# Edge features of the last graph layer made one edge stage earlier, and index columns copied two groups ahead

## The chip, the cores and the metric

The kernel runs on one core of a Trainium2 chip. The metric is the device time of one execution, in microseconds (us); lower is better. Engines are named as in the profile: PE is TensorE's matmul, PEld its weight load, DVE is VectorE, ACT is ScalarE, POOL is GpSimd, SP is SyncE (here it only issues DMAs).

## The reference

Four graph layers over 50,000 nodes and 50,000 edges, with 128 features. Every layer gathers a row per edge by `src`, makes a message, sums the messages by `dst` (sorted), and normalises `x + result`. The third and the last layer are

```
L2: out = segment_sum((x * node_vec1)[src], dst) * node_vec1_n2
L3: ef  = relu(edge_attr_64 @ We1 + be1) @ We2 + be2
    ef  = ef * sigmoid(edge_weight[:, None] @ Wt + bt)
    msg = relu(concat(x[src], ef) @ Wn1 + bn1) @ Wn2 + bn2
    out = segment_sum(msg, dst) + x
```

`ef`, the edge features of the last layer, depends on inputs and weights alone, and not on `x`. All of it is float32.

## The kernel before, in words

Edges and nodes are padded to R = 50,176 rows, 392 tiles of 128. An order stage and an index stage come first. Then each layer has an edge stage, which writes sums to DRAM, and a node stage, which reads them and writes the new `x`. Layers 0 and 1 use `edge_stage`; layers 2 and 3 (the third and the last) use `group_stage`, which takes 4 tiles (512 edges) as one group: 98 groups. A barrier of all engines stands between stages. Everything before the third edge stage, and the node stages, are as they are in both kernels but for constants.

In `group_stage` each engine runs its own loop over groups (`walk_groups`), in which the first three and the last turns are written out and the rest is a hardware loop; a turn is 2 groups. Within a step the order of the work is fixed by the code, the engines meet only in semaphores:

- POOL (L1207 to L1217) issues four indirect DMAs a group, each gathering 128 rows of `x` by `idx` into `gathered`, which holds two groups. It waits for `indexed` (the index columns are there) and for the place of two groups ago to be free: in the third stage by `consumed` (PE has multiplied that tile), in the last by `turned`.
- ACT copies the index columns (`copy_indices`, L1264) in the same step as the group, into one of two buffers, after the gathers of two groups ago have landed. In the third stage its step is copy_indices(g), empty(g-1) (sums out of PSUM, L1292), take_out(g-2) (L1300). In the last it is copy_indices(g), features(g) (relu, L1272, and sigmoid, L1275), empty(g-3), relu_message(g-2) (L1283).
- PE in the third stage: add_up(g) (a blank product, four products of gathered rows with one-hot matrices, L1372, a blank product, L1375), finish(g-1) (four transposes, L1389). In the last: features(g) (`p_e1`, L1333), finish(g-4) (L1387), turn(g-1) (L1325), features2(g-1) (`p_e2`, L1340), add_up(g-3), multiply(g-2) (L1349 to L1351). A float32 product is two instructions on PE.
- DVE in the third stage: make_hot(g) (L1424), join(g-1) (L1435, L1438). In the last: take_out(g-4), copy_turned(g-1), make_hot(g-2), weigh(g-1) (the edge features `ef`, L1456), join(g-3).
- SP in the third stage: store(g-3) (L1239). In the last: load_features(g) (64 rows of raw edge attributes, L1226, and the edge weight spread over 128 partitions, L1228), store(g-5). A closing store (L1252) ends both.

Of the kernel before, what the change touches and what calls it, by code (L numbers as in the profile page):

```python
# [12 lines left out]
P = 128  # L13
# [91 lines left out]
class Group:  # L105


    def __init__(self, i, k, unroll):
        self.i, self.k, self.unroll = i, k, unroll
        self.n = i * unroll + k  # L110
        self.b = k % 2
        self.slot = k % unroll
        self.round = i + k // unroll
        self.real = not isinstance(i, int) or 0 <= self.n < GROUPS
# [210 lines left out]
def constants_stage(nc, c, A):  # L325

    with ExitStack() as ctx:
# [3 lines left out]
        def sb(name, shape, dt=FP32):  # L331
# [25 lines left out]
            (c.cols[:, 2:3], A["L3_gnn_Wt"]),  # L357
            (c.cols[:, 3:4], A["L3_gnn_bt"]),
# [3 lines left out]
        with nc.Block() as block:  # L362
            @block.sync
            def _(sp):
                sp.wait_ge(padded, 2)
# [20 lines left out]
            @block.vector  # L386
            def _(dve):
                dve.memset(c.we9[:, :], 0.0).then_inc(padded, 1)
                dve.memset(c.we1[:, :], 0.0).then_inc(padded, 1)
                dve.memset(c.ones[:, :], 1.0)  # L390
# [769 lines left out]
def group_stage(nc, c, layer, A, rows_in, sums):  # L1160
# [3 lines left out]
    with ExitStack() as ctx:  # L1164
# [6 lines left out]
        idx = sb("idx", [P, 2, QUAD], I32)  # L1171
# [6 lines left out]
        p_out = [ps(f"p_out{j}", [P, QUAD, D]) for j in range(2)]  # L1178
        if layer == 3:
            xT = sb("xT", [P, 2, QUAD, P])  # L1180
            msg = sb("msg", [P, 2, QUAD, D])
            raw = sb("raw", [P, 2, SPAN])
            weight = sb("weight", [P, 2, SPAN])
            h1 = sb("h1", [P, 2, SPAN])
            tw = sb("tw", [P, 2, SPAN])
            ef = sb("ef", [P, 2, QUAD, P])
            p_T = ps("p_T", [P, QUAD, P])
            p_z = ps("p_z", [P, QUAD, D])
            p_e1 = ps("p_e1", [P, SPAN])
            p_e2 = ps("p_e2", [P, SPAN])  # L1190
        (indexed, consumed, hot, scaled, summed, emptied, fixed, carried, finished, ready, passed, passed_act,
         turned, copied, product, message, e_h1, e_relu, e_tw, e_done, e_ef, cleared_carry, padded) = sems(
            nc, ctx, L, "indexed", "consumed", "hot", "scaled", "summed", "emptied", "fixed", "carried", "finished",
            "ready", "passed", "passed_act", "turned", "copied", "product", "message", "e_h1", "e_relu", "e_tw",
            "e_done", "e_ef", "cleared_carry", "padded")
        got = c.got
        stored = Ring(nc, f"{L}_stored", 2)
        drained = nc.alloc_semaphore(f"{L}_drained")
        if layer == 3:
            raw_in = Ring(nc, f"{L}_raw_in", 2)  # L1200
            weight_in = Ring(nc, f"{L}_weight_in", 2)

        with nc.Block() as block:
            @block.gpsimd
            def _(pool):
                def step(g):
                    wait(pool, indexed, g.n + 1)  # L1207
                    for k in range(QUAD):
                        if layer == 2:
                            wait(pool, consumed, (g.n - 2) * QUAD + k + 1)  # L1210
                        else:
                            wait(pool, turned, g.n - 1)
                        pool.sem_inc(passed, 1)
                        pool.indirect_dma_start(gathered[:, g.b, k, :], None, rows_in,  # L1214
                                                bass.IndirectOffsetOnAxis(ap=idx[:, g.b, k:k + 1], axis=0))\
                            .then_inc(got[g.b * QUAD + k], 16)
                walk_groups(pool, step)  # L1217

            @block.sync
            def _(sp):  # L1220
                def load_features(g):
# [5 lines left out]
                    wait(sp, e_tw, g.n - 1)  # L1227
                    sp.dma_start(weight[:, g.b, :], A["weight"][cols].partition_broadcast(P))\  # L1228
                        .then_inc(weight_in[g.b], 16)

                def store(g):
# [6 lines left out]
                    wait(sp, stored[last.b], 16 * last.round + 16)  # L1238
# [3 lines left out]
                if layer == 3:  # L1242
# [3 lines left out]
                def step(g):  # L1246
                    if layer == 3:
                        load_features(g)
                    store(g.back(5 if layer == 3 else 3))
                walk_groups(sp, step, 5 if layer == 3 else 3)  # L1250
# [3 lines left out]
                for b in (0, 1):  # L1254
                    sp.wait_ge(stored[b], 16 * (GROUPS // 2))

            @block.scalar
            def _(act):
                def copy_indices(g):
                    if not g.real:  # L1260
                        return
                    for k in range(QUAD):
                        wait(act, got[g.b * QUAD + k], got.base[g.b * QUAD + k] + 16 * g.round)
                    act.copy(idx[:, g.b, :], c.src[:, g.tiles()]).then_inc(indexed, 1)  # L1264

                def features(g):
                    if not g.real:
# [5 lines left out]
                    act.wait_ge(weight_in[g.b], 16 * g.round + 16)  # L1273
                    wait(act, e_ef, g.n - 1)
                    act.activation(tw[:, g.b, :], weight[:, g.b, :], ACT.Sigmoid, scale=c.cols[:, 2:3],  # L1275
                                   bias=c.cols[:, 3:4]).then_inc(e_tw, 1)
# [18 lines left out]
                def take_out(g):  # L1295
# [3 lines left out]
                    wait(act, stored[g.b], 16 * g.round)  # L1299
                    act.copy(out[:, g.b, :, :], p_out[g.b][:, :, :]).then_inc(ready, 1)  # L1300

                if layer == 3:
# [5 lines left out]
                    walk_groups(act, step, 3)  # L1308
                else:
                    def step(g):  # L1310
                        copy_indices(g)
                        empty(g.back(1))
                        take_out(g.back(2))
                    walk_groups(act, step, 2)

            @block.tensor
            def _(pe):
                def turn(g):
# [3 lines left out]
                    for k in range(QUAD):  # L1322
                        s = g.b * QUAD + k
                        pe.wait_ge(got[s], got.base[s] + 16 * g.round + 16)
# [3 lines left out]
                def features(g):  # L1328
                    if not g.real:
                        return  # L1330
                    pe.wait_ge(raw_in[g.b], 16 * g.round + 16)
                    wait(pe, e_relu, g.n)
                    pe.matmul(p_e1[:, :], c.we1[:, :], raw[:, g.b, :], start=True, stop=True).then_inc(e_h1, 1)  # L1333
# [8 lines left out]
                def multiply(g):  # L1342
# [4 lines left out]
                    pe.wait_ge(e_ef, g.n + 1)  # L1347
# [6 lines left out]
                def add_up(g):  # L1354
# [11 lines left out]
                    for k in range(QUAD):  # L1366
                        if layer == 2:
                            s = g.b * QUAD + k
                            pe.wait_ge(got[s], got.base[s] + 16 * g.round + 16)
# [22 lines left out]
                if layer == 3:  # L1392
                    def step(g):
                        features(g)
                        finish(g.back(4))
                        turn(g.back(1))
                        features2(g.back(1))
                        add_up(g.back(3))
                        multiply(g.back(2))
                    walk_groups(pe, step, 4)  # L1400
                else:
                    def step(g):
                        add_up(g)
                        finish(g.back(1))
                    walk_groups(pe, step, 1)

            @block.vector
            def _(dve):
                if layer == 3:
                    dve.memset(raw[:, :, :], 0.0).then_inc(padded, 1)  # L1410
# [37 lines left out]
                def weigh(g):  # L1448
# [6 lines left out]
                    wait(dve, product, g.n - 1)  # L1455
# [3 lines left out]
                def take_out(g):  # L1459
# [3 lines left out]
                    wait(dve, stored[g.b], 16 * g.round)  # L1463
                    dve.tensor_copy(out[:, g.b, :, :], p_out[g.b][:, :, :]).then_inc(ready, 1)

                if layer == 3:
                    def step(g):
# [3 lines left out]
                        weigh(g.back(1))  # L1471
                        join(g.back(3))
                    walk_groups(dve, step, 4)
                else:
# [3 lines left out]
                    walk_groups(dve, step, 1)  # L1478
# [316 lines left out]
class Constants:  # L1795


    def __init__(self, nc, ctx):
# [22 lines left out]
        self.cols = sb("cols", [P, 4])  # L1821
# [35 lines left out]
def program(nc, A, out):  # L1857
    with ExitStack() as ctx:
        c = Constants(nc, ctx)
        sums = nc.dram_tensor("sums", [DUMP + R + P, AUG], FP32).ap()  # L1860
        tight = nc.dram_tensor("tight", [R + SPAN + P, D], FP32).ap()
# [8 lines left out]
        for layer in range(4):  # L1870
# [4 lines left out]
            else:  # L1875
                group_stage(nc, c, layer, S, x, tight)
# [54 lines left out]
```

## Time and profile before

| | us |
|---|---|
| median of 3 runs (4085.55 to 4090.62) | 4087.72 |
| the profiled execution | 4084.55 |
| its span, first to last instruction | 4083.0 |
| busy: PE | 3482.5 (85%) |
| busy: DVE | 3023.4 (74%) |
| busy: ACT | 2098.3 (51%) |
| busy: POOL | 1926.9 (47%) |

Times of the trace count from the start of the span. The third edge stage runs from about 2269 to 2787, its node stage to 3126, the last edge stage to 3787 and the last node stage to the end. POOL's busy time is the time in which it writes the descriptors of its DMAs. The granted clock is TensorE's, as a share of 2.4 GHz (0.50 is 1.2 GHz).

### The profile page before, as it was taken

How to read it: one execution, taken by the hardware profiler on the slowest of the kernel's cores; microseconds unless marked ns; L12 is line 12 of the kernel's file. 1: busy time of each engine (PE TensorE's matmuls, PEld its weight loads, DVE VectorE, ACT ScalarE, POOL GpSimd, SP SyncE). 2: the span in 40 equal slices, each digit the busy share in tenths (PEclk: the TensorE clock that was granted, in tenths of full speed). 3: DMA queues.
4: the chain of work that ended last, by engine and by line, in shares of the span. 5: the costliest groups of instructions: out<-in, count | busy, mean ns of one | idle time of the engine just before them, and what ended most of it. 6: DMA issues, size and time to landing. Idle time of an engine off the chain costs nothing. (4 is left out here: it accounts for less than half of the span.)

```text
span 4083.0 us, 110554 instructions
## 1 busy us (share of the span) xinstructions
PE 3482.5 (85%) x18958; PEld 2525.8 (62%) x18959; DVE 3023.4 (74%) x12216; ACT 2098.3 (51%) x6178; POOL 1926.9 (47%) x2461
## 2 busy tenths in 40 slices
PE   1399998999899999999888667776666999999898
PEld 1288887888555555555555445554554777877554
DVE  5799997888799999999777332326996444444798
ACT  0033333777677777777566322223554444443566
POOL 0177775222344444444233577773333555555333
PEclk9999999999999999999999676665555999999999
DMA  5154545777322222222599333336775444444787
GB/s 189 31 112 110 112 110 126 217 213 213 105 57 57 57 57 57 57 57 57 154 292 293 111 100 102 102 99 193 235 237 164 144 138 141 144 139 128 240 276 247
DMA packets 492583, 578.81 MB, mean 142 GB/s; under 512 B 83616, under 2 KB 340774, under 8 KB 492184
## 3 DMA queue, kind: packets, MB, share of 16 engines
q0 software_dynamic: 94080, 233.17, 21.9%
q1 hardware_dynamic: 341982, 242.10, 19.9%
q10 hardware_dynamic: 56448, 102.79, 6.8%
q14 instruction: 53, 0.43, 0.0%
q8 instruction: 20, 0.33, 0.0%
HBM read 370.46 MB, written 222.91 MB: 145 GB/s over the span
## 5 line engine op out<-in xcount | busy, mean ns | idle before, releaser
L1214 POOL DMA_INDIRECT group_gathered<-rows,group_idx x784 | 740.7, 945 | 446.8 <-ACT group_idx L1264 214.3
L996 PE MATMUL edge_p_z<-w,edge_xT 128*128 128x512 f32 x1568 | 752.4, 601 | 0.0
L1094 DVE SCALAR_TENSOR_TENSOR edge_pick<-edge_p_z,is_rel,edge_pick 128x128 f32<-128x128 f32 x2352 | 642.7, 344 | 23.5 <-issue 13.3
L811 POOL DMA_INDIRECT edge_gathered<-rows,edge_idx x392 | 375.0, 957 | 493.7 <-PE edge_p_T L974 476.4
L1661 PEld LDWEIGHTS node_p_y<-node_sumrows,node_place 128*128 128x128 f32 x2352 | 372.0, 239 | 370.0 <-issue 186.4
L1661 PE MATMUL node_p_y<-node_sumrows,node_place 128*128 128x128 f32 x2352 | 433.6, 340 | 191.4 <-DVE node_place L1699 128.7
L1019 PEld LDWEIGHTS edge_p_sum<-edge_msg,edge_one_hot 128*128 128x128 f32 x3136 | 440.4, 191 | 194.4 <-DVE edge_msg L1104 84.5
L811 POOL DMA_INDIRECT edge_gathered<-in_x_aug,edge_idx x392 | 370.4, 945 | 298.0 <-ACT edge_idx L795 199.6
L1019 PE MATMUL edge_p_sum<-edge_msg,edge_one_hot 128*128 128x132 f32 (+1 forms) x3136 | 481.6, 277 | 2.8 <-DVE edge_acc L1121 2.8
L1292 ACT COPY group_totals<-group_p_acc 128x512 f32<-128x512 f32 x196 | 114.7, 585 | 600.6 <-PE group_p_acc L1375 598.1
L996 PEld LDWEIGHTS edge_p_z<-w,edge_xT 128*128 128x128 f32 x1568 | 258.2, 190 | 210.3 <-DVE edge_pick L1094 187.2
L1372 PE MATMUL group_p_acc<-group_one_hot,group_gathered 128*128 128x128 f32 x784 | 239.4, 419 | 139.7 <-DMA group_gathered<-rows,group_idx 138.2
L1593 ACT ACTIVATE node_out<-node_y,node_shift,node_rstd 128x128 f32<-128x128 f32 x784 | 322.7, 482 | 61.9 <-DVE node_shift L1770 60.3
L1549 POOL DMA_DIRECT2D node_x<-rows x294 | 157.8, 537 | 393.0 <-DVE node_y L1729 127.6
L1435 DVE TENSOR_SCALAR group_totals<-group_carry,joins,group_totals 128x1 f32<-128x1 f32 x196 | 53.5, 273 | 389.7 <-ACT group_totals L1292 389.7
L1372 PEld LDWEIGHTS group_p_acc<-group_one_hot,group_gathered 128*128 128x128 f32 x784 | 179.5, 280 | 213.6 <-issue 199.9
L931 ACT ACTIVATE edge_pick<-edge_p_z,is_rel 128x128 f32<-128x128 f32 x784 | 244.8, 363 | 127.6 <-PE edge_p_z L996 58.0
L1593 ACT ACTIVATE node_out<-node_p_y,node_shift,node_rstd 128x128 f32<-128x128 f32 x784 | 293.6, 454 | 29.5 <-DVE node_shift L1770 24.1
L1699 DVE TENSOR_TENSOR node_place<-ramp,node_of 128x512 f32<-128x512 f32 x392 | 268.4, 685 | 21.6 <-PEq L87 13.6
L920 ACT ACTIVATE edge_one_hot<-edge_away,inv_cols,minus_inv 128x256 f32<-128x256 f32 x392 | 235.3, 600 | 79.6 <-ACT edge_away L916 76.6
L974 PE MATMUL edge_p_T<-ident,edge_gathered 128*128 128x128 f32 x784 | 231.4, 295 | 47.2 <-DMA edge_gathered<-in_x_aug,edge_idx 23.6
L1121 DVE SCALAR_TENSOR_TENSOR edge_acc<-edge_out,goes_on,edge_p_sum 128x132 f32<-128x132 f32 (+1 forms) x784 | 269.2, 343 | 2.2 <-issue 0.3
(234 smaller groups left out, 7398.5 us busy)
## 6 DMA issues: line engine op xcount, KB each, us to landing
rows<-node_out ACTq DMA_DIRECT2D x294, 256.0 KB, 3.1
node_x<-rows POOLq DMA_DIRECT2D x294, 256.0 KB, 4.0
tight<-group_out SPq DMA_DIRECT2D x196, 256.0 KB, 2.1
node_sumrows<-tight SPq DMA_DIRECT2D x588, 64.0 KB, 3.5
sums<-edge_out SPq DMA_DIRECT2D x392, 66.0 KB
node_x<-in_x_aug POOLq DMA_DIRECT2D x98, 264.0 KB, 3.1
sums<-edge_out SPq DMA_DIRECT2D x392, 64.0 KB
group_weight<-by_dst_weight SPq DMA_DIRECT2D x98, 256.0 KB, 3.5
```

The costliest lines, as they stand in the source:

```text
L811: pool.indirect_dma_start(gathered[:, t.slot, :], None, rows_in, bass.IndirectOffsetOnAxis(ap=idx[:, t.slot:t.slot + 1], axis=0))\
L920: act.activation(one_hot[:, t.j, :], away[:, t.b, :], ACT.Relu, bias=c.inv[:, t.col()], scale=c.minus_inv[:, t.col()]).then_inc(hot, 1)
L931: ins = act.activation(pick[:, r, t.b, :], p_z[t.b][:, r, :], ACT.Copy, scale=c.is_rel[:, bass.ds(t.n, 1), r])
L996: ins = pe.matmul(p_z[t.b][:, rels, :], x, c.w1[:, rels, :], start=True, stop=True)
L1019: ins = pe.matmul(p_sum[t.slot % n_sum][:, half, :], one_hot[:, t.j, half * P:half * P + P], rows, start=True, stop=True)
L1094: dve.scalar_tensor_tensor(pick[:, r % 2, j, :], p_z[j][:, r, :], c.is_rel[:, bass.ds(t.n, 1), r], pick[:, r % 2, j, :], ALU.mult, ALU.add ...
L1121: dve.scalar_tensor_tensor(acc[:, 0:wide], out[:, t.slot, 0:wide], c.goes_on[:, t.col()], p_sum[t.slot % n_sum][:, 1, :], ALU.mult, ALU.ad ...
L1214: pool.indirect_dma_start(gathered[:, g.b, k, :], None, rows_in, bass.IndirectOffsetOnAxis(ap=idx[:, g.b, k:k + 1], axis=0))\
L1372: ins = pe.matmul(p_acc[g.b][:, cols], rows, one_hot[:, g.b, k, :], start=False, stop=False)
L1593: ins = act.activation(out[:, s, k, :], src, ACT.Identity, bias=shift[:, s, k:k + 1], scale=rstd[:, s, k:k + 1])
L1661: ins = pe.matmul(p_y[s][:, k, :], place[:, g.b, k, :], sumrows[:, s, k, :], start=k == 0, stop=layer == 2 and k == QUAD - 1)
L1699: dve.tensor_tensor(place[:, g.b, :, :], c.ramp[:, None, 0:P].to_broadcast([P, QUAD, P]), c.node_of[:, g.tiles()][:, :, None].to_broadcast ...
```

## The change

The edge features of the last layer are made in the third edge stage, stored to a DRAM tensor `features_at` of 128 x R (256 KB a group), and loaded in the last. The spread weight is gone: the weight is one more row of `raw`, and a third product (`p_tw`, with a matrix `wt` of rows Wt and bt) makes the argument of the sigmoid in PSUM. Index columns are copied two groups ahead into four buffers, and a turn of the loops in `group_stage` is 4 groups on every engine. Cut to its core:

```diff
-        idx = sb("idx", [P, 2, QUAD], I32)
+        idx = sb("idx", [P, 4, QUAD], I32)
+        if layer == 2:
+            raw, h1, tw = ... ; p_e1, p_e2, p_tw = ...
...
-                walk_groups(pool, step)
+                walk_groups(pool, step, unroll=4)
...  # SyncE
+                def load_raw(g):
+                    wait(sp, e_h1, g.n - 1)
+                    sp.sem_inc(passed_sp, 1)
+                    sp.dma_start(raw[0:ER, g.b, :], A["raw64"][:, cols]).then_inc(raw_in[g.b], 16)
+                    sp.dma_start(raw[ER:ER + 1, g.b, :], A["weight"][cols]).then_inc(raw_in[g.b], 16)
+                def store_features(g):
+                    sp.wait_ge(e_ef, g.n + 1)
+                    sp.sem_inc(passed_sp, 1)
+                    sp.dma_start(features_at[:, bass.ds(g.n * SPAN, SPAN)], ef[:, g.b, ...]).then_inc(ef_out[g.b], 16)
+                def load_features(g):
+                    wait(sp, product, g.n - 1)
+                    sp.sem_inc(passed_sp, 1)
+                    sp.dma_start(ef[:, g.b, ...], features_at[:, bass.ds(g.n * SPAN, SPAN)]).then_inc(ef_in[g.b], 16)
                 def step(g):
+                    if layer == 2:
+                        load_raw(g)
+                        store_features(g.back(2))
+                        store(g.back(3))
+                    else:
                         load_features(g)
+                        store(g.back(5))
...  # ScalarE
-                        wait(act, got[...], got.base[...] + 16 * g.round)
-                    act.copy(idx[:, g.b, :], c.src[:, g.tiles()]).then_inc(indexed, 1)
+                        wait(act, got[...], got.base[...] + 16 * (g.pair - 1))
+                    act.copy(idx[:, g.slot, :], c.src[:, g.tiles()]).then_inc(indexed, 1)
-                    act.activation(tw[:, g.b, :], weight[:, g.b, :], ACT.Sigmoid, scale=..., bias=...).then_inc(e_tw, 1)
+                    act.activation(tw[:, g.b, :], p_tw[:, :], ACT.Sigmoid).then_inc(e_tw, 1)
+                copy_indices(Group(0, 0, 4)); copy_indices(Group(0, 1, 4))
                 if layer == 3:
-                        copy_indices(g)
-                        features(g)
+                        copy_indices(g.back(-2))
                         empty(g.back(3))
                         relu_message(g.back(2))
                 else:
-                        copy_indices(g)
+                        copy_indices(g.back(-2))
+                        features(g)
                         empty(g.back(1))
                         take_out(g.back(2))
...  # TensorE
                 def features(g):
+                    wait(pe, e_tw, g.n)
+                    pe.matmul(p_e1[:, :], c.we1[:, :], raw[:, g.b, :], start=True, stop=True)
+                    pe.matmul(p_tw[:, :], c.wt[:, :], raw[:, g.b, :], start=True, stop=True).then_inc(e_h1, 1)
                 def multiply(g):
-                    pe.wait_ge(e_ef, g.n + 1)
+                    pe.wait_ge(ef_in[g.b], 16 * g.pair + 16)
                 if layer == 3:
-                        features(g)
                         finish(g.back(4)); turn(g.back(1))
-                        features2(g.back(1))
                         add_up(g.back(3)); multiply(g.back(2))
                 else:
+                        features(g)
                         add_up(g)
+                        features2(g.back(1))
                         finish(g.back(1))
...  # VectorE
-                if layer == 3:
-                    dve.memset(raw[:, :, :], 0.0).then_inc(padded, 1)
+                if layer == 2:
+                    dve.memset(raw[:, :, :], 1.0).then_inc(padded, 1)
-                    wait(dve, product, g.n - 1)          # weigh
+                    wait(dve, ef_out[g.b], 16 * g.pair)
                 if layer == 3:
                         take_out(g.back(4)); copy_turned(g.back(1)); make_hot(g.back(2))
-                        weigh(g.back(1))
                         join(g.back(3))
                 else:
                         make_hot(g)
                         join(g.back(1))
+                        weigh(g.back(1))
```

`g.pair` is the number of earlier groups with the same buffer of two.

## Rows read from the trace of the kernel before

**Rows 1.** Windows: busy time of each engine (instructions), granted clock, DMA share, GB/s.

```profile
2269.00:2787.00 518.00, 366.76 (x1372) 265.92 (x1372) 152.00 (x586) 121.90 (x292) 370.90 (x392) 0.66 0.32 99
...
3126.00:3787.00 661.00, 642.47 (x4214) 510.61 (x4214) 314.51 (x885) 263.92 (x490) 369.85 (x392) 0.98 0.46 136
...
2340.00:2360.00 20.00, 12.66 (x54) 9.03 (x54) 6.08 (x23) 4.31 (x13) 14.88 (x16) 0.83 0.34 105
...
3145.00:3150.00 5.00, 5.00 (x25) 4.32 (x24) 0.75 (x1) 0.92 (x3) 0.26 (x1) 0.63 0.05 14
```

**Rows 2.** Waits of the stretch 3200 to 3700: total us, times, longest us.

```profile
POOL group_gathered L1214 <- ACT group_idx L1264: 135.5, 76, 3.3
```

**Rows 3.** Line 1214 over the whole trace: duration ns min/median/max.

```profile
L1214 POOL DMA_INDIRECT group_gathered<-rows,group_idx x784: 938/944/1065, 2269.4 to 3765.3; - x196
```

**Rows 4.** Timeline: first gather and its use, last gather and closing store, third edge stage.

```profile
2269.42 1.00 POOL L1214 DMA_INDIRECT group_gathered<-rows,group_idx  x1 [19.41 <-ACT group_idx L1264]
...
2272.03 0.77 PE L1372 MATMUL group_p_acc<-group_one_hot,group_gathered 128*128 128x128 f32 x2 [2.14 <-DMA group_gathered<-rows,group_idx]
...
2775.50 0.94 POOL L1214 DMA_INDIRECT group_gathered<-rows,group_idx  x1 [0.30 <-issue]
...
2784.48 0.33 SPq L1252 DMA_DIRECT2D tight<-zeros  x1
```

**Rows 5.** Timeline: first and last gather of the last edge stage.

```profile
3126.71 1.00 POOL L1214 DMA_INDIRECT group_gathered<-rows,group_idx  x1 [21.54 <-ACT group_idx L1264]
...
3765.31 0.94 POOL L1214 DMA_INDIRECT group_gathered<-rows,group_idx  x1 [0.30 <-issue]
```

**Rows 6.** Timeline of the last edge stage: start us, duration us, engine, line, operation [idle before].

```profile
3450.14 1.02 PE L1340 MATMUL group_p_e<-group_h,we 128*128 128x512 f32 x2
...
3451.00 0.38 PE L1362 MATMUL group_p_acc<-blank 128*128 128x512 bf16 x1
...
3451.97 0.73 DVE L1456 SCALAR_TENSOR_TENSOR group_ef<-group_p_e,cols,group_tw 128x512 f32<-128x512 f32 x1
...
3452.53 0.58 ACT L1292 COPY group_totals<-group_p_acc 128x512 f32<-128x512 f32 x1 [2.12 <-PE group_p_acc L1375]
...
3453.24 0.27 DVE L1435 TENSOR_SCALAR group_totals<-group_carry,joins,group_totals 128x1 f32<-128x1 f32 x1 [0.54 <-ACT group_totals L1292]
...
3454.32 1.02 PE L1333 MATMUL group_p_e<-group_raw,we 128*128 128x512 f32 x2
...
3455.18 1.05 PE L1387 MATMUL group_p_out<-wn,group_totals 128*128 128x128 f32 x8
...
3455.46 0.69 ACT L1272 ACTIVATE group_h<-group_p_e,cols 128x512 f32<-128x512 f32 x1 [0.20 <-PE group_p_e L1333]
...
3456.05 0.80 ACT L1275 ACTIVATE group_tw<-group_weight,cols 128x512 f32<-128x512 f32 x1
...
3456.15 0.94 POOL L1214 DMA_INDIRECT group_gathered<-rows,group_idx  x1 [1.72 <-ACT group_idx L1264]
```

**Rows 7.** Timeline of the last edge stage's end.

```profile
3773.42 1.05 PE L1387 MATMUL group_p_out<-wn,group_totals 128*128 128x128 f32 x8
...
3777.63 1.05 PE L1387 MATMUL group_p_out<-wn,group_totals 128*128 128x128 f32 x8
...
3784.17 0.33 SPq L1252 DMA_DIRECT2D tight<-zeros  x1
```

**Rows 8.** DMA issues of the page: queue, count, KB each, median us to landing.

```profile
group_weight<-by_dst_weight SPq DMA_DIRECT2D x98, 256.0 KB, 3.5
```

**Rows 9.** Timeline of the last edge stage's start: a product at the lower clock.

```profile
3143.12 1.92 PE L1340 MATMUL group_p_e<-group_h,we 128*128 128x512 f32 x2
...
3144.83 0.63 PE L1349 MATMUL group_p_z<-wn1a,group_xT 128*128 128x128 f32 x2
```

**Rows 10.** Timeline of SyncE's queue in the last edge stage.

```profile
3457.24 0.35 SPq L1239 DMA_DIRECT2D tight<-group_out  x1
...
3458.13 0.51 SPq L1226 DMA_DIRECT2D group_raw<-by_dst_raw  x1
```

More of the change, by code:

```diff
@@ L364, in _ @@
             def _(sp):
[L365 removed]
+                sp.wait_ge(padded, 3)
                 for dst, src in loads:
@@ L1155, in _, with group_stage @@
                 dve.nop().then_inc(ended, 1)
-def group_stage(nc, c, layer, A, rows_in, sums):
+def group_stage(nc, c, layer, A, rows_in, sums, features_at):
     L = f"group{layer}"
@@ L1178, in group_stage @@
         p_out = [ps(f"p_out{j}", [P, QUAD, D]) for j in range(2)]
+        ef = sb("ef", [P, 2, QUAD, P])
+        if layer == 2:
+            raw = sb("raw", [P, 2, SPAN])
+            h1 = sb("h1", [P, 2, SPAN])
+            tw = sb("tw", [P, 2, SPAN])
+            p_e1 = ps("p_e1", [P, SPAN])
+            p_e2 = ps("p_e2", [P, SPAN])
+            p_tw = ps("p_tw", [P, SPAN])
         if layer == 3:
@@ L1181, in group_stage @@
             msg = sb("msg", [P, 2, QUAD, D])
[L1182 to L1186, printed above, removed]
             p_T = ps("p_T", [P, QUAD, P])
             p_z = ps("p_z", [P, QUAD, D])
-            p_e1 = ps("p_e1", [P, SPAN])
-            p_e2 = ps("p_e2", [P, SPAN])
         (indexed, consumed, hot, scaled, summed, emptied, fixed, carried, finished, ready, passed, passed_act,
-         turned, copied, product, message, e_h1, e_relu, e_tw, e_done, e_ef, cleared_carry, padded) = sems(
+         turned, copied, product, message, e_h1, e_relu, e_tw, e_done, e_ef, cleared_carry, padded, passed_sp) = sems(
             nc, ctx, L, "indexed", "consumed", "hot", "scaled", "summed", "emptied", "fixed", "carried", "finished",
             "ready", "passed", "passed_act", "turned", "copied", "product", "message", "e_h1", "e_relu", "e_tw",
-            "e_done", "e_ef", "cleared_carry", "padded")
+            "e_done", "e_ef", "cleared_carry", "padded", "passed_sp")
         got = c.got
@@ L1225, in load_features @@
                     wait(sp, e_h1, g.n - 1)
+                    sp.sem_inc(passed_sp, 1)
                     sp.dma_start(raw[0:ER, g.b, :], A["raw64"][:, cols]).then_inc(raw_in[g.b], 16)
-                    wait(sp, e_tw, g.n - 1)
-                    sp.dma_start(weight[:, g.b, :], A["weight"][cols].partition_broadcast(P))\
-                        .then_inc(weight_in[g.b], 16)
+                    sp.dma_start(raw[ER:ER + 1, g.b, :], A["weight"][cols]).then_inc(raw_in[g.b], 16)
+                def store_features(g):
+                    if not g.real:
+                        return
+                    sp.wait_ge(e_ef, g.n + 1)
+                    sp.sem_inc(passed_sp, 1)
+                    sp.dma_start(features_at[:, bass.ds(g.n * SPAN, SPAN)],
+                                 ef[:, g.b, :, :].rearrange("c k p -> c (k p)")).then_inc(ef_out[g.b], 16)
+                def load_features(g):
+                    if not g.real:
+                        return
+                    wait(sp, product, g.n - 1)
+                    sp.sem_inc(passed_sp, 1)
+                    sp.dma_start(ef[:, g.b, :, :].rearrange("c k p -> c (k p)"),
+                                 features_at[:, bass.ds(g.n * SPAN, SPAN)]).then_inc(ef_in[g.b], 16)
                 def store(g):
@@ L1237, in store @@
                     last = g.back(1)
-                    wait(sp, stored[last.b], 16 * last.round + 16)
+                    wait(sp, stored[last.b], 16 * last.pair + 16)
                     sp.dma_start(sums[bass.ds(row, SPAN), :].rearrange("(p k) d -> p k d", k=QUAD),
                                  out[:, g.b, :, :]).then_inc(stored[g.b], 16)
-                if layer == 3:
+                if layer == 2:
                     sp.wait_ge(c.raw64_ready, 16)
@@ L1246, in step @@
                 def step(g):
-                    if layer == 3:
+                    if layer == 2:
+                        load_raw(g)
+                        store_features(g.back(2))
+                        store(g.back(3))
+                    else:
                         load_features(g)
-                    store(g.back(5 if layer == 3 else 3))
-                walk_groups(sp, step, 5 if layer == 3 else 3)
+                        store(g.back(5))
+                walk_groups(sp, step, 5 if layer == 3 else 3, unroll=4)
                 row = sp.value_load(c.group_row[0:1, GROUPS:GROUPS + 1], min_val=0, max_val=R + SPAN)
@@ L1262, in copy_indices @@
                     for k in range(QUAD):
-                        wait(act, got[g.b * QUAD + k], got.base[g.b * QUAD + k] + 16 * g.round)
-                    act.copy(idx[:, g.b, :], c.src[:, g.tiles()]).then_inc(indexed, 1)
+                        wait(act, got[g.b * QUAD + k], got.base[g.b * QUAD + k] + 16 * (g.pair - 1))
+                    act.copy(idx[:, g.slot, :], c.src[:, g.tiles()]).then_inc(indexed, 1)
                 def features(g):
@@ L1323, in turn @@
                         s = g.b * QUAD + k
-                        pe.wait_ge(got[s], got.base[s] + 16 * g.round + 16)
+                        pe.wait_ge(got[s], got.base[s] + 16 * g.pair + 16)
                         ins = pe.transpose(p_T[:, k, :], gathered[:, g.b, k, :], c.ident[:, :])
@@ L1330, in features @@
                         return
-                    pe.wait_ge(raw_in[g.b], 16 * g.round + 16)
+                    pe.wait_ge(raw_in[g.b], 32 * g.pair + 32)
                     wait(pe, e_relu, g.n)
-                    pe.matmul(p_e1[:, :], c.we1[:, :], raw[:, g.b, :], start=True, stop=True).then_inc(e_h1, 1)
+                    wait(pe, e_tw, g.n)
+                    pe.matmul(p_e1[:, :], c.we1[:, :], raw[:, g.b, :], start=True, stop=True)
+                    pe.matmul(p_tw[:, :], c.wt[:, :], raw[:, g.b, :], start=True, stop=True).then_inc(e_h1, 1)
                 def features2(g):
@@ L1368, in add_up @@
                             s = g.b * QUAD + k
-                            pe.wait_ge(got[s], got.base[s] + 16 * g.round + 16)
+                            pe.wait_ge(got[s], got.base[s] + 16 * g.pair + 16)
                         rows = gathered[:, g.b, k, :] if layer == 2 else msg[:, g.b, k, :]
@@ L1462, in take_out @@
                     dve.wait_ge(finished, g.n + 1)
-                    wait(dve, stored[g.b], 16 * g.round)
+                    wait(dve, stored[g.b], 16 * g.pair)
                     dve.tensor_copy(out[:, g.b, :, :], p_out[g.b][:, :, :]).then_inc(ready, 1)
@@ L1470, in step @@
                         make_hot(g.back(2))
-                        weigh(g.back(1))
                         join(g.back(3))
-                    walk_groups(dve, step, 4)
+                    walk_groups(dve, step, 4, unroll=4)
                 else:
@@ L1477, in step @@
                         join(g.back(1))
-                    walk_groups(dve, step, 1)
+                        weigh(g.back(1))
+                    walk_groups(dve, step, 1, unroll=4)
 def node_stage(nc, c, layer, rows_in, rows_out, sums):
```

39 lines of the change are left out of this document (22 added, 17 removed).

## The prediction, made before the changed kernel ran

> **What bounds the kernel now.** The change touches two stages, so I read the windows first, one for each stage [rows 1]. In the last edge stage PE is busy 642.47 of 661 us at a granted clock of 0.98 while POOL is busy 369.85 us: PE is the bound. In the third edge stage it is the other way round: PE has 366.76 of 518 us, at a mean clock of 0.66, and POOL 370.90 us. The waits of the last stage say that POOL stands still there for its index columns, 135.5 us in 76 waits [rows 2], which costs nothing as long as PE is the bound.
>
> Then the length of one gather: 944 ns in the median, 1065 at most [rows 3], and the idle time between two with nothing to wait for is 0.30 us (last gather of [rows 4]). So four gathers cannot go faster than 4 x 1.244 = 4.98 us a group. This is the floor of both stages. The third stage starts 391 gathers in 2775.50 - 2269.42 = 506.1 us, 5.18 us a group [rows 4], so it is 0.2 above it. The last stage needs 3765.31 - 3126.71 = 638.6 us, 6.53 a group [rows 5].
>
> **The last stage, part by part.** PE loses two products of 512 columns. The timeline prices one: it starts at 3450.14, the next work at 3451.00 (0.86 us), and the other from 3454.32 to 3455.18 is 0.86 too [rows 6]. That gives 6.53 - 1.72 = 4.81 us a group. The end of the stage gives it another way: once features and turn have run out, the period is 3777.63 - 3773.42 = 4.21 us [rows 7]; the turn adds four passes at the spacing of the eight of finish (1.05 us in all, 0.11 apart, [rows 6]), about 0.5, so 4.7. Both are under 4.98. ACT loses relu and sigmoid (0.69 and 0.80), DVE one pass of 0.73 [rows 6]; neither was late. PE stops being the bound and POOL takes its place, if its index columns are there: the copy then stood behind the ACT work of its own step, and the gather started 1.72 us late [rows 6]; two groups ahead it is done at least one step before it is asked for. The other wait of the gather, `turned` of two groups ago, has room: a first gather is used 2.6 us after its issue starts (2269.42 to 2272.03, [rows 4]), and POOL needs 5 us for the group between.
>
> What is added: the load of `ef`, 256 KB from SP's queue after multiply(g-2), wanted two steps (about 8 us) later. The nearest row is the spread weight, 256 KB in 3.5 us [rows 8]. Hidden. SP issues one DMA less. If that cover were gone it would cost what exceeds 8 us.
>
> The period I take is 5.03 us, the floor and a little for loop ends; bounds 4.98 and 5.2. 97.75 x 5.03 = 492 us from first to last gather. Before it, the stage starts at the low clock: PE needs twice its time for a few groups (a product is 3144.83 - 3143.12 = 1.71 us there, [rows 9]) until the clock rises, as it did when PE ran without a gap at 3145 to 3150 [rows 1]; 4 us for that, between 0 and 10. From the last gather to the closing store it was 3784.17 - 3765.31 = 18.9 us [rows 5, 7], less one product, 18.0. Sum 514 against 3784.17 - 3126.71 = 657.5: **-143.5 us**, between -153 and -125.
>
> **The third stage.** PE gains three products: 3 x 0.86 = 2.58 us at the full clock. What it has already is twelve passes at 0.11 and two blank products of about 0.22, 1.8 us; together 4.3 to 4.4, under the floor. At the low clock it would be twice that, 8.7. Which clock holds is the largest risk. At 2340 to 2360 it was 0.83, with PE busy 12.66 of 20 us and only 1.8 us of full-clock work in 5.2 [rows 1]; at 3145 to 3150 it rose under work without a gap. With 4.35 in 5.1, and no gap at all as long as the clock is low, I take it as high but for the first groups. The Trainium skill ("TensorE: Matmul & The Clock Gate", section "HAM oscillation — how this bites in real kernels") warns that an engine which waits for data between batches of matmuls can fall back to the slow clock again and again; the clock of 0.66 in this stage before agrees with that. By it the stage would be the second rival below.
>
> Three chains run round the engines, and each must be under 4.98 us.
> First, features(g) to ACT to join to finish(g-1) to features(g+1), because ACT now does relu and sigmoid ahead of empty(g-1), and PE's finish(g-1) waits for DVE's join(g-1) behind that. Start of the product to start of relu is 3455.46 - 3454.32 = 1.14, and 0.86 for the second product; relu to the next ACT start 3456.05 - 3455.46 = 0.59; sigmoid 0.6 (0.8 at most, its duration before); empty to join 3453.24 - 3452.53 = 0.71 [rows 6]; join 0.27 and its handover, 0.35; four transposes, 0.44. Sum 4.69, or 4.9.
> Second, weigh stands on DVE ahead of the next make_hot: it delays the one-hot matrices by 0.73 us after a product that ends well before them; an estimate of 4.4 to 4.7 a group, from the same rows.
> Third, SP: load_raw(g+1) is queued behind the store of ef(g-2), which waits for weigh(g-2), and behind the store of sums. From the second product 1.14, weigh 0.73 [rows 6], handover 0.2, two issues at up to 3458.13 - 3457.24 = 0.89 each [rows 10], landing 2.6 to 3.5 ([rows 4, 8]); then PE's two products 1.72 and add_up 1.5. That is 9.7 to 10.7 us for two steps, 4.85 to 5.35 a group. This one may show.
>
> What is removed: the late index copy, the 0.2 us over the floor. What is added in transfers: 128 KB of raw, 2 KB of weight and 256 KB out. The last stage moved 384 KB more than the third did, and its DMA engines were busy 0.46 x 6.53 = 3.0 us a group against 0.32 x 5.18 = 1.7 [rows 1]; so about 3 us in 5.1, a share of 0.6, no bound.
>
> I take 5.08 us (bounds 4.98 and 5.35): 97.75 x 5.08 = 496.6. The start costs 5 us more (0 to 12: raw must land before the first add_up, two products of 1.71, a low clock), the end 3 more than the 2784.48 - 2775.50 = 9.0 it was, for a last product and a last store. Sum 513.6 against 515.1 [rows 4]: **-1.5 us**, between -15 and +37.
>
> In the node stages and everything before nothing changes; the first node stage may load an ACT table once, the last edge stage once less.
>
> **Sum.** -143.5 - 1.5 = -145 us. The profiled execution took 4084.55 us (span 4083.0), so 3939.5; the median of the runs lies 3.2 us over it, most of it their scatter, and I say 3941.
>
> **Rivals.**
> 1. The chains of the third stage are late by more than my sums (SP's above all): 5.35 to 6.1 us a group, middle 5.7, is +61 us: 4002. For it: three chains within 6% of the floor. Against: gathers may run almost two groups ahead, so single delays are absorbed.
> 2. Slower than before: PE stays at 1.2 GHz in the third stage. Place: the six added passes. Price: 8.7 instead of 5.08 us, 97.75 x 3.6 = +352, time 4293. It decides from a period of 5.18 + 145/98 = 6.6 us on, about half the stage at the low clock. For it: 0.66 before. Against: at that clock PE has no gap, and work without a gap raised the clock [rows 1].
> 3. The last stage does not reach the gathers' pace, as the index columns or the ef load are late, or PE and its handovers need 5.5: +46, 3987. Against: the 4.21 us at the end, with all handovers in it [rows 7].
> 4. Now that POOL sets the pace twice, anything that slows its descriptor writing counts. If every gather took the longest row, 1.065, it would be 0.48 us a group and +47 in each stage, 4035. Against: 944 in the median in both stages, beside DVE's work [rows 3]. The Trainium skill ("SBUF — State Buffer", section "SBUF: two separate sides") says that a VectorE copy in its two-port mode locks GpSimd out of a shared port while it writes descriptors, and tells of a DMA of 620 ns that became 3100. By it the gathers beside one-hot building would be several times longer; the rows show nothing of the kind.
>
> **How the numbers follow.** Forecast 62% (own range 3917 to 3968), rival 1 22%, rival 3 7%, rival 2 4%, rival 4 1%, anything else 4%. The low end is both stages at the floor with no loss at their starts: 4084.6 - 153 - 15 = 3917. Upward the range goes to 4002, the middle of rival 1, which leaves out its other half, rivals 2 and 4 and the rest, about 2 in 10. About 0.2% (8 us) is what a measurement here can tell from no change: faster 0.95, same 0.01, slower 0.04.
>
> **What would show it.** In the profile after: POOL's gathers 1.24 us apart in both stages with no wait for index columns; PE's clock near 1.0 in the third stage; 98 groups from first to last gather in about 497 and 492 us; PE with gaps in the last stage. A wait of PE for raw, or of finish for join, in most groups would be rival 1; a clock at 0.5 rival 2. The forecast is wrong if the gathers of either stage are more than 5.4 us a group apart.

## The result, and the profile after

The changed kernel takes 4041.32 us in the median of four runs (4021.68 to 4050.42) against 4088.22 us before (4085.55 to 4090.62): a ratio of 0.9879, interval 0.984 to 0.9918. It is faster by 47 us, and I had forecast 147, with a range that ended at 4002. The sign was right, the size a third of what was forecast.

The profiled execution took 4046.25 us. The windows of the two stages, in the same stretches as before [rows 1] (busy time of PE, PEld, DVE, ACT, POOL, granted clock, DMA share, GB/s):

```profile
2269.00:2787.00 518.00, 465.91 (x1956) 259.62 (x1955) 213.22 (x678) 219.46 (x487) 365.77 (x387) 0.99 0.53 171
...
3126.00:3787.00 661.00, 545.72 (x3963) 491.48 (x3964) 271.48 (x911) 143.50 (x341) 386.30 (x421) 0.92 0.42 132
```

The third stage, whose clock was 0.66, now runs at 0.99, as forecast. The last stage fell from 0.98 to 0.92: PE now has gaps, and some of its time at the lower level. The second window still holds 41 us of the last node stage, since the stage ends earlier; over the stage alone, 3132 to 3746, the clock is 0.93.

First and last gather and closing store of each stage (timeline), which answer to [rows 4, 5] and the last of [rows 7]:

```profile
2262.25 1.00 POOL L1219 DMA_INDIRECT group_gathered<-rows,group_idx  x1 [19.59 <-ACT group_idx L1290]
...
2777.05 0.95 POOL L1219 DMA_INDIRECT group_gathered<-rows,group_idx  x1 [0.30 <-issue]
...
2791.64 0.34 SPq L1276 DMA_DIRECT2D tight<-zeros  x1
...
3132.38 0.99 POOL L1219 DMA_INDIRECT group_gathered<-rows,group_idx  x1 [21.80 <-ACT group_idx L1290]
...
3720.43 0.94 POOL L1219 DMA_INDIRECT group_gathered<-rows,group_idx  x1 [0.30 <-issue]
...
3745.58 0.34 SPq L1276 DMA_DIRECT2D tight<-zeros  x1
```

| us | before | forecast | after |
|---|---|---|---|
| third stage, first to last gather (a group) | 506.1 (5.18) | 496.6 (5.08) | 514.8 (5.27) |
| third stage, first gather to closing store | 515.1 | 513.6 | 529.4 |
| last stage, first to last gather (a group) | 638.6 (6.53) | 492 (5.03) | 588.1 (6.02) |
| last stage, first gather to closing store | 657.5 | 514 | 613.2 |

The last stage gained 44 us and not 143.5, the third lost 14 and did not gain 1.5. That is 115 us; what lies before, between and after the stages came out 8 us shorter than in the profile before, which leaves the 107 us between 3939.5 and 4046.25.

Where the last stage waits (stretch 3200 to 3700: total us, times, longest), first the engines, then SyncE's queue:

```profile
DVE group_out L1492 <- DMA tight<-group_out: 258.7, 75, 5.1
...
POOL group_gathered L1219 <- PE group_p_T L1351: 101.1, 50, 3.7
...
SPq L1247 <- PE group_p_z L1379: 360.8, 82, 7.1
```

The index columns are out of it, as forecast: where [rows 2] had 135.5 us in 76 waits there is now one such wait, at the stage's start. In their place DVE waits for a store of sums to land, and SyncE for PE's multiply. The timeline shows how they hang together:

```profile
3303.60 0.38 PE L1379 MATMUL group_p_z<-bias_all,ones 128*128 128x512 bf16 x1
...
3304.22 0.34 SPq L1248 DMA_DIRECT2D group_ef<-features_at  x1
...
3305.27 0.35 SPq L1259 DMA_DIRECT2D tight<-group_out  x1
...
3307.86 0.69 DVE L1492 COPY group_out<-group_p_out 128x512 f32<-128x512 f32 x1 [4.57 <-DMA tight<-group_out]
...
3308.47 0.68 DVE L1474 COPY group_xT<-group_p_T 128x512 f32<-128x512 f32 x1
...
3309.07 0.86 DVE L1449 TENSOR_SCALAR group_one_hot<-ramp,near_cols 128x128 f32<-128x128 f32 x4
...
3309.85 0.27 DVE L1463 TENSOR_SCALAR group_totals<-group_carry,joins,group_totals 128x1 f32<-128x1 f32 x1
...
3310.17 1.16 PE L1415 MATMUL group_p_out<-wn,group_totals 128*128 128x128 f32 x8 [1.54 <-DVE group_totals L1463]
...
3314.71 0.38 PE L1379 MATMUL group_p_z<-bias_all,ones 128*128 128x512 bf16 x1
```

multiply(g-2) comes to its last product (3303.60); only then does SyncE load the features of g (3304.22), and only behind that does it store the sums of g-5 (3305.27). The store lands at about 3307.8. take_out(g-3) on DVE waits for it, as `out` has two buffers; copy_turned, make_hot and join stand behind take_out; finish(g-2) on PE waits for join; and the multiply of two steps later ends this round (3314.71). That is 11.1 us for two groups, 5.55 a group, at the full clock.

In the kernel before, the loads ahead of the store waited for PE's product and ACT's sigmoid of two groups ago (`e_h1`, `e_tw`), which come early in the steps of PE and ACT. So SyncE reached its store before the sums were there (it waited for take_out, 303 us in 77 waits of 3200 to 3700), and the store went out 0.86 us after its take_out began (here to the store at 3457.24 of [rows 10]):

```profile
3456.38 0.69 DVE L1464 COPY group_out<-group_p_out 128x512 f32<-128x512 f32 x1 [2.58 <-PE group_p_out L1387]
```

take_out waited there for PE's product alone (186.6 us in 76 waits of 3200 to 3700), never for the store.

The round shown is one of the shorter ones. From 3162.65 on, the stage has 47 rounds from one multiply to the second after it. In 27 of them the clock is 1.00 throughout, and they take 5.75 us a group in the median; the other 20 have a spell at the lower clock and take 6.65. One of each, as windows:

```profile
3348.20:3359.59 11.39, 9.84 (x81) 8.91 (x78) 4.91 (x18) 2.53 (x6) 7.55 (x9) 1.00 0.45 138
...
3422.06:3435.41 13.35, 11.12 (x80) 10.44 (x78) 4.99 (x16) 2.53 (x6) 7.48 (x9) 0.87 0.38 118
```

So at the full clock the late store costs some 0.7 us a group over the gathers' pace of 5.0, and the rounds with the lower clock, four in ten, take 0.9 more.

In the third stage, SyncE again (waits of 2200 to 2900, then the timeline):

```profile
PEld group_p_e L1360 <- DMA group_raw<-by_dst_weight: 62.7, 64, 15.5
PE group_p_e L1360 <- DMA group_raw<-by_dst_weight: 62.0, 75, 14.6
```

```profile
2465.35 0.49 SPq L1232 DMA_DIRECT2D group_raw<-by_dst_raw  x1
...
2465.94 0.42 SPq L1233 DMA_DIRECT2D group_raw<-by_dst_weight  x1
...
2468.30 0.35 SPq L1240 DMA_DIRECT2D features_at<-group_ef  x1
2468.47 0.30 PEld L1360 LDWEIGHTS group_p_e<-group_raw,we 128*128 128x128 f32 x2 [0.94 <-DMA group_raw<-by_dst_weight]
...
2469.76 0.33 SPq L1259 DMA_DIRECT2D tight<-group_out  x1
...
2470.36 0.49 SPq L1232 DMA_DIRECT2D group_raw<-by_dst_raw  x1
```

features(g) starts when the raw rows and the weight row land, 2.5 us after the second was issued (2465.94 to 2468.47). The next raw rows are issued at 2470.36, behind the features' store, which waited for DVE (2468.30), and the store of sums (2469.76). This is the third chain of the prediction.

### The profile page after: what moved, and what is told of

It reads as the page before. It is cut to its first block and busy times, and to the rows that moved or that the text cites. A ratio compares the mean times of both kernels' runs of the same rounds, so it can differ in the third digit from the quotient of the medians.

```text
span 4044.4 us, 110663 instructions
## 1 busy us (share of the span) xinstructions
PE 3448.9 (85%) x19154; PEld 2478.3 (61%) x19155; DVE 3010.4 (74%) x12217; ACT 2061.0 (51%) x6178; POOL 1928.4 (48%) x2461
## 5 line engine op out<-in xcount | busy, mean ns | idle before, releaser
L1492 DVE COPY group_out<-group_p_out 128x512 f32<-128x512 f32 x98 | 67.8, 691 | 315.9 <-DMA tight<-group_out 293.2
L1727 DVE TENSOR_TENSOR node_place<-ramp,node_of 128x512 f32<-128x512 f32 x392 | 268.3, 685 | 21.4 <-PEq L87 14.6
L1609 ACT ACTIVATE node_std<-node_moments,eps 128x4 f32<-128x4 f32 x392 | 116.6, 297 | 286.4 <-ACT node_out L1621 177.5
```

Source lines behind the costliest of these rows:

```text
L1727: dve.tensor_tensor(place[:, g.b, :, :], c.ramp[:, None, 0:P].to_broadcast([P, QUAD, P]), c.node_of[:, g.tiles()][:, :, None].to_broadcast ...
```

## The experiments

Each was run beside the kernel before, on the same chip as it, in two series; the median of the kernel before was 4084.7 us in the first and 4087.7 in the second (four buffers, turns alone, index columns undone). "First to last gather" is read as above.

**Stores one group earlier in the last stage.**

```diff
                         load_features(g)
-                        store(g.back(5))
+                        store(g.back(4))
```

> Edit: in the last edge stage SyncE stores the sums of group g-4 instead of g-5 behind the load of features g. Theory S (SyncE's queue: the store stands behind a load that waits for multiply(g-2), so DVE's take_out waits for it to land): the DVE wait for the store (293 us in 85 waits) falls under 30 us, first to last gather of the last stage goes from 588 to about 500 us, total near 3955 us (changed kernel 4041). Rival C (the clock falls in PE's gaps and the slow passes hold everything up; the store is only a bystander): the last stage stays above 570 us, total above 4020. Rival D (traffic of the feature loads): as C.

Measured: 3946.41 us (3944.38 to 3949.23), ratio 0.9661 (0.9645 to 0.9677). One number in the order of SyncE's work is worth 95 us. Gathers, a window and DVE's wait in the last stage:

```profile
3139.39 0.99 POOL L1219 DMA_INDIRECT group_gathered<-rows,group_idx  x1 [21.51 <-ACT group_idx L1290]
...
3628.90 0.94 POOL L1219 DMA_INDIRECT group_gathered<-rows,group_idx  x1 [0.30 <-issue]
...
3200.00:3580.00 380.00, 367.32 (x2963) 341.52 (x2963) 192.50 (x608) 98.24 (x228) 287.42 (x304) 1.00 0.52 157
...
DVE group_out L1492 <- PE group_p_out L1415: 124.2, 76, 1.8
```

489.5 us from first to last gather (before the edit 588.1), 5.01 us a group: the pace of POOL. take_out waits for PE's product and no longer for the store. The clock is 1.00 in a window in which the changed kernel had 0.94. Theory S holds. Rival C falls: the low clock was a consequence of the gaps.

**Four buffers for the loaded features.** The load then waits for an older multiply; SyncE's order and the traffic stay.

```diff
-        ef = sb("ef", [P, 2, QUAD, P])
+        ef = sb("ef", [P, 2 if layer == 2 else 4, QUAD, P])
...
-                    wait(sp, product, g.n - 1)
+                    wait(sp, product, g.n - 3)
```

> Changed kernel with four buffers for the loaded features in the last stage, so that SyncE's load of group g waits for multiply(g-4) and not for multiply(g-2); the order of SyncE's work stays (load g, store g-5), and so does the traffic. Theory S (what hurts is that the store waits behind a load that waits for PE): as good as storing one group earlier, last stage 490 to 495 us from first to last gather, total about 3948. Rival T (the store lands late because 256 KB of load are issued just ahead of it, and storing a group earlier only bought time): gain under a third of that, last stage above 555 us.

Measured: 3947.28 us (3942.28 to 3949.38), ratio 0.9656 (0.964 to 0.9672); 489.0 us from first to last gather in the last stage (3138.67 to 3627.62). The same gain with the load still just ahead of the store: it is not the traffic of the load but the wait in front of it. Rival T falls.

**Raw rows one group ahead in the third stage.** SyncE issues the load of g+1 at the head of step g, before it waits for the features of g-2.

```diff
                     if layer == 2:
-                        load_raw(g)
+                        load_raw(g.back(-1))
                         store_features(g.back(2))
                         store(g.back(3))
...
+                if layer == 2:
+                    load_raw(Group(0, 0, 4))
```

> Edit: in the third edge stage SyncE loads the raw rows of group g+1 at the head of step g, before it waits for the features of g-2. Theory R (the load queued behind two stores paces the stage): PE's wait for raw (62 us) goes, first to last gather of the third stage 515 to about 495 us, total 20 us under the changed kernel, near 4020. Rival J (ACT's relu and sigmoid ahead of the sums, then join, then finish paces it): the wait moves to join, the stage stays at 510 to 515 us, total within 5 us of the changed kernel.

Measured: 4001.81 us (3997.97 to 4014.76), ratio 0.9795 (0.9779 to 0.9811), 40 us under the changed kernel's median. The third stage (timeline):

```profile
2264.42 0.99 POOL L1219 DMA_INDIRECT group_gathered<-rows,group_idx  x1 [19.68 <-ACT group_idx L1292]
...
2754.28 0.94 POOL L1219 DMA_INDIRECT group_gathered<-rows,group_idx  x1 [0.30 <-issue]
```

489.9 us instead of 514.8: the pace of POOL here too. PE's wait for raw, 36.9 us in 62 waits of 2300 to 2700 in the changed kernel, is gone, and theory R holds. The 25 us between the stages' lengths are what the edit gives. The rest of the 40 I do not put down to it: the last stage came out at 581.7 instead of 588.1 without being edited, and the times of both kernels in which it is disturbed scatter by 17 to 29 us, against 5 to 8 where it is mended.

**Both edits.**

> Both edits, in the last and in the third edge stage. If they are independent the savings add: under theories S and R about 3930 us, both stages at 5.0 us a group; under the rivals above 4020.

Measured: 3917.7 us (3914.93 to 3923.02), ratio 0.9595 (0.9579 to 0.9611), the fastest version. Windows, and the first and last gathers of both stages:

```profile
2300.00:2700.00 400.00, 368.13 (x1594) 215.61 (x1594) 176.40 (x560) 177.75 (x399) 302.62 (x320) 1.00 0.57 183
3200.00:3580.00 380.00, 367.14 (x2964) 341.67 (x2964) 192.67 (x608) 98.25 (x228) 287.36 (x305) 1.00 0.51 157
...
2263.82 0.99 POOL L1219 DMA_INDIRECT group_gathered<-rows,group_idx  x1 [20.38 <-ACT group_idx L1292]
...
2753.61 0.95 POOL L1219 DMA_INDIRECT group_gathered<-rows,group_idx  x1 [0.30 <-issue]
...
3108.85 0.99 POOL L1219 DMA_INDIRECT group_gathered<-rows,group_idx  x1 [21.82 <-ACT group_idx L1292]
...
3598.11 0.94 POOL L1219 DMA_INDIRECT group_gathered<-rows,group_idx  x1 [0.31 <-issue]
```

489.8 and 489.3 us, 5.01 a group in both. The low end of the prediction, both stages at the floor with nothing lost, was 3917. That the two figures meet is partly luck: from first gather to closing store the stages took 504.1 and 507.8 us, which alone gives 3924; the rest of the kernel came out 6 us shorter.

**Index columns alone.** The kernel before, with four index buffers copied two groups ahead and turns of four groups, and the features left in the last stage.

```diff
-                        copy_indices(g)
+                        copy_indices(g.back(-2))
...
-                walk_groups(pool, step)
+                walk_groups(pool, step, unroll=4)
```

> Kernel before with only the index columns two groups ahead and the turns of four groups. Theory F (descriptor writing is the floor, the late index copy cost 0.2 us a group in the third stage and nothing in the last): third stage 506 to about 489 us from first to last gather, last stage 639 +- 5, total 4070. Rival: the 0.2 us are loop ends of POOL or PE waits, and the last stage gains from fewer loop ends: third stage 500 or more, last stage 625 to 630.

Measured: 4051.47 us (4049.41 to 4056.68), ratio 0.9918 (0.9902 to 0.9935), 33 us and not 18. Third stage 490.0 us from first to last gather (2272.98 to 2763.02), as expected; last stage 618.8 (3116.30 to 3735.12), which theory F had at 639.

**Turns of four groups alone**, to split that gain.

```diff
-                walk_groups(pool, step)
+                walk_groups(pool, step, unroll=4)
```

> Kernel before with turns of four groups alone (index columns as before). Theory: the 16 us that the third stage gained from both come from the index columns, the 20 us of the last stage from fewer loop ends, as PE is the bound there and its periods were 6.40 and 6.65 in turn: third stage 503 to 506 us, last stage 620 to 628, total about 4070. Rival: the last stage gained from index columns being there at its start: last stage 635 or more here, total 4085.

Measured: 4085.2 us (4080.93 to 4092.56), ratio 0.9995 (0.9985 to 1.0004): no change. Third stage 507.5 us, last 636.8 (3131.74 to 3768.56). My theory of loop ends falls; all of it comes from the index columns. Two groups that follow each other in the last stage of the kernel before, and two of "index columns alone", show part of how (POOL's first gather of a group):

```profile
3352.39 0.94 POOL L1214 DMA_INDIRECT group_gathered<-rows,group_idx  x1 [1.71 <-ACT group_idx L1264]
...
3359.03 0.94 POOL L1214 DMA_INDIRECT group_gathered<-rows,group_idx  x1 [1.95 <-ACT group_idx L1264]
```

```profile
3311.00 0.94 POOL L1215 DMA_INDIRECT group_gathered<-rows,group_idx  x1 [1.68 <-PE group_p_T L1328]
...
3317.38 0.94 POOL L1215 DMA_INDIRECT group_gathered<-rows,group_idx  x1 [1.69 <-PE group_p_T L1328]
```

With the columns in time the period is 6.36 to 6.38 us again and again. Before, it was mostly between 6.3 and 6.7 (6.64 in the two shown), about 0.1 us a group more and some 11 us over the stage. PE waited there at some of its turns for gathered rows (PEld 3.6 us in 7 waits of 3200 to 3700), and with the columns in time never; what else makes up the 0.1 us is not shown. The other 8 us lie in the first ten groups, where gathers at 3135.51 and 3150.41 waited 4.02 us for their columns and 5.14 us for PE's turn.

**Index columns undone.** The kernel with both SyncE edits, but with the columns copied in the step of their own group, in both stages. As in the kernel before, the copy waits again for the gathers of two groups ago to land.

```diff
-                        wait(act, got[...], got.base[...] + 16 * (g.pair - 1))
+                        wait(act, got[...], got.base[...] + 16 * g.pair)
...
-                copy_indices(Group(0, 0, 4)); copy_indices(Group(0, 1, 4))
...
-                        copy_indices(g.back(-2))
+                        copy_indices(g)
```

> The kernel with both SyncE edits, but the index columns copied in the step of their own group (four buffers and turns of four stay). Theory: now that PE is not the bound, the late copy is on the path. In the last stage a gather starts 1.1 us after a copy that waits for the message of g-3, its last rows land 6.4 us later and turn, add_up and multiply follow: 5.5 to 6.0 us a group, 540 to 585 us from first to last gather against 489; third stage 495 to 510 against 490. Total 3975 to 4030 against 3918. Rival: two gathered groups in flight absorb it, total under 3935.

Measured: 4413.94 us (4410.29 to 4418.77), ratio 1.0804 (1.0786 to 1.0822): slower than before by 326 us, and by 496 than the same kernel with the columns in time. The sign was as expected, the size far off: 750.7 us in the third stage (7.68 a group), where I had expected 495 to 510, and 722.9 in the last (3367.79 to 4090.68; 7.40 a group) against 540 to 585. The third stage (waits of 2300 to 2700, and the timeline):

```profile
POOL group_gathered L1219 <- ACT group_idx L1292: 145.1, 48, 6.3
...
2501.46 0.94 POOL L1219 DMA_INDIRECT group_gathered<-rows,group_idx  x1 [5.16 <-ACT group_idx L1292]
...
2516.24 0.23 ACT L1292 COPY group_idx<-src_cols 128x4 int32 x1
...
2517.36 0.94 POOL L1219 DMA_INDIRECT group_gathered<-rows,group_idx  x1 [6.23 <-ACT group_idx L1292]
```

On ACT the copy for g now stands behind features(g-1), that behind PE's features(g-1), and that behind add_up(g-2), which needs the gathers of g-2. So POOL gets through two groups and then stands still, 15.9 us for the two (2501.46 to 2517.36), and with gaps of this size PE spends a third of the time at its lower clock: 0.83 over 2400 to 2900. In the last stage the long waits of POOL end with PE's turns (139.7 us in 28 waits of 3500 to 3900); which round sets the 7.40 us there was not worked out.

## Why the prediction was wrong

- *The last stage at the gathers' pace, 5.03 us a group.* This is the step that failed: the stage missed its forecast by 99 us, the third stage by 16, and the rest of the kernel gave back 8 of them. PE without the two products, the index columns in time, the gathers taking over as the bound: all this is right, as 5.01 us a group shows once SyncE is in order. The error is in the sentence on the load of `ef`. I asked whether the load would land in time ("Hidden. SP issues one DMA less") and not what is queued behind the wait in front of it. The wait moved from the head of PE's step g-2 to the end of its step g, where multiply(g-2) stands, and the store of sums stands behind it. I put that at nothing; the runs show a round of 5.55 to 6.65 us a group in its place: multiply to load, load to store, a landing of 2.6, then take_out, copy_turned, make_hot and join. The landing and the spacing of two issues were in rows I had.
- *The floor of 4.98 us.* Right: 5.01 in both stages where nothing else holds them, and the work added on DVE and SyncE in the third stage left the median gather at 944 to 945 ns.
- *The clock of the third stage.* Right: 0.99. The Trainium skill ("TensorE: Matmul & The Clock Gate", section "HAM oscillation — how this bites in real kernels") says that an engine that stops for data can drop to the slow clock again and again. It shows here in the last stage, at 0.94 with the late store and 1.00 without, though what PE stopped for was DVE's join (77.2 us in 45 waits of 3200 to 3700), not data from memory.
- *The third stage, 5.08 us a group.* Bounds right, value too low: 5.27, at the upper end of the third chain (its terms add up to 9.7 to 10.6 us for two steps, 5.29 a group at most, and not to 10.7 and 5.35). The named chain was the one, as the raw rows one group ahead show. The term sized too low is the two issues at up to 0.89 us: from the store of the features to the next raw rows it is 2.06 us (2468.30 to 2470.36), and the weight row follows 0.59 later. And I took a middle of floor and chain, where a period is the longest of them. From first to last gather this is 18 us. The end of the stage came to 14.6 us instead of 12; the start's 5 us more cannot be told apart from the period.
- *Index columns.* "Costs nothing as long as PE is the bound" is wrong by 18 us in the last stage: 636.8 to 618.8. In the third, where I had put the 0.2 us a group over the floor down to them, they gave it: 507.5 to 490.0. And what they are worth depends on the rest: 33 us alone, 496 with the features moved and both SyncE edits.
- *Rivals.* Rival 3, the last stage off the gathers' pace, was what happened, with 7% and sized at half of it (+46 against +99). Of the reasons that it names, neither the index columns nor the load of `ef` was late; the handovers were. What I held against it, 4.21 us a group at the stage's end with all handovers in it, does not bear on it: there SyncE's wait had moved nowhere. Rival 1 happened as well, in small: 5.27 where it began at 5.35, by SP's chain. Its sentence that gathers may run almost two groups ahead and so absorb delays holds for single delays, not for a round that is longer every time. Rivals 2 and 4 did not occur: the clock of the third stage was 0.99, and the median gather 945 ns in each stage.
- *Bounds.* Two do not follow from their terms: the upper end of the last stage comes to -121 us and not -125, that of the third to +32 and not +37. The range ended at the middle of rival 1 and does not rest on them.

Open: the split of the last stage between the round and the lower clock is read from one trace, by sorting its rounds; both go when the store is in time, and no run held one fixed.

## What to carry to other kernels

When a transfer is put into a queue that works in order, look first at what it waits for, and then at what stands behind it and who waits for that; a load that is ready long before it is wanted can still cost 95 us through the store behind it. Where several rounds through the engines lie within some per cent of the bound, the period is the longest, not the middle, and the cheap remedy is to issue loads a group earlier or stores a group sooner. A prefetch whose late arrival "costs nothing" now is the first thing to move when the bound is about to change.

## What was not expected of the hardware

Gaps in PE's work cost twice. In the last stage of the changed kernel PE was idle 60 of 380 us (320.00 busy) and its clock fell to 0.94. Its four runs also scatter over 29 us (4021.68 to 4050.42), and those of the mended one over 8. That the gaps bring the scatter is not shown: the kernel before scattered over 5 us in four runs and over 18 in seven others (4080.45 to 4098.65), and the kernel with the index columns undone, at 0.83 in its third stage, over 8. POOL's descriptor writing did not move at all: 944 to 947 ns in the median in every kernel here, whether its DMA engines were busy 0.32 or 0.57 of the time.
